# Other order tables for the two halves and the preparation of a four-layer cross-attention model

## The diff under test

The strings of `ORDER` for GpSimd, TensorE, ScalarE and VectorE are replaced. The table of the load queue (SP), the generators, their steps and their waits stay. Every strand keeps its own order; only the interleaving of `p`, `a` and `b` on each engine changes.

```diff
--- before.py
+++ after.py
@@ -110,26 +110,29 @@
 
 ORDER = {
     "POOL": (
-        "p a b a p b p49 b p a p23 a2 p a p b3 p7 a3 p a b3 a b a b2 a b a3 b a b2 a4 b3 a2 b4 "
+        "p2 a b a b p48 b p a p24 a p3 b a p3 b2 a2 p a3 b3 a b a b2 a b a2 p3 a b a b4 a b a3 b a2 b3 "
     ),
     "PE": (
-        "p3 a3 b3 a2 p3 b a b2 a b a b a b a b a2 b a b2 a6 b a b5 a b a4 b a b4 a b p3 b5 p2 a4 p b p2 b a p3 a "
-        "b p3 a b3 a2 b a2 b3 a7 b2 a6 b2 a8 b a3 b2 a4 b3 a2 b8 a p4 a2 b4 a b3 a2 b a2 b p2 a3 p4 a b a b2 p a5 "
-        "b a b2 p b a b a4 b a b p b a2 b a3 p a b5 a b2 p b a b3 a b2 p2 b5 p b a2 b a p b p b a2 b3 a6 b a2 b "
-        "a3 b a b2 a7 b a b4 a4 b a b2 a b a4 b a b5 a b a b a b5 a4 b7 a b a b a3 b4 a3 b3 a2 b2 a7 b4 a4 b5 a "
-        "b3 a3 b a2 b2 a b a b a3 b2 a9 b3 a2 b a7 b a b2 a3 b a7 b10 a2 b a b11 a7 b7 a2 b6 a b6 a2 b3 a b "
+        "p3 a3 b3 a p2 a p b a b2 a2 b3 a2 b a3 b a b2 a5 b a b6 a4 b a2 b4 a p b p3 b2 a b a b a p2 b a b p2 b p "
+        "a p a b3 p4 a b2 a4 b3 a b a b a7 p a b a3 b a b a b a5 b a3 p a b a p a b a b a3 b8 a p a2 b3 a b4 a2 p "
+        "b p a2 b a2 p3 a2 p b a b2 p a5 b a p a b2 a b a b a p a b a b3 a2 p a2 b a b a b4 a b p2 b a b2 a b3 p "
+        "b2 p b4 a2 b a p b2 a2 b3 p a4 b a4 b a3 b a b2 a7 b4 a b a4 b a b3 a4 b a2 b6 a2 b a b4 a b a3 b7 a b a "
+        "b a2 b4 a4 b2 a3 b3 a6 b3 a b a3 b4 a b3 a b a2 b a2 b3 a2 b a2 b2 a9 b a b a b2 a4 b a b a3 b a b a3 b4 "
+        "a3 b a2 b a b3 a2 b a b a2 b3 a b7 a b a4 b5 a b2 a b3 a b9 a b a b2 a b "
     ),
     "ACT": (
-        "p3 a2 b2 a b p a b a2 b2 a3 b3 a4 b4 a4 b5 p a b2 p a2 b p b a2 b2 a4 b2 a11 b8 a3 b3 a4 p a b3 a2 b a2 "
-        "b a2 b2 a4 b2 a b4 a b6 a2 b a2 b2 a b a2 b a3 b2 a4 b a3 b3 a4 b3 a b a b3 a b2 a2 b3 a b a2 b3 a2 b3 a "
-        "b2 a3 b a2 b a b2 a b a9 b a b a6 b a4 b3 a b2 a2 b5 a4 b8 a2 b2 a2 b6 a b2 a b5 "
+        "p3 a2 b2 a b a b a2 b a b a2 b3 a2 p b a2 b3 a2 b a b a b3 p a b p b a2 b2 a2 b4 a3 p a9 b2 a3 b6 a3 b3 "
+        "a2 p a3 b3 a3 b a3 b3 a4 b3 a b3 a b6 a3 b a b2 a b a2 b a3 b2 a3 b a3 b a b2 a2 b a2 b2 a b a b3 a b2 a "
+        "b2 a b a b a2 b3 a2 b3 a b2 a3 b a2 b a b2 a b a7 b a3 b a b a5 b3 a2 b2 a5 b5 a2 b3 a b2 a b a2 b4 a b a "
+        "b4 a b2 a b6 "
     ),
     "DVE": (
-        "p2 a3 b2 a b p5 b a5 p2 b4 p a b3 a2 b a2 b a b2 a3 b3 a4 b4 p2 b2 p2 a2 p2 b6 p a5 b a p a p b3 a b a2 "
-        "b3 a9 b a5 b3 a4 b5 a4 b a8 b4 a4 p2 a2 b2 a4 b2 a b3 a5 b2 a b3 a5 b4 a2 b2 a2 b10 a2 b p2 a b5 p a3 b3 "
-        "p b a4 b p b a2 b p b3 p a2 b2 a4 b2 a p a5 b2 a6 p2 b a b p a3 p a b5 a3 b5 a2 b3 a b3 a5 b a b a b a b "
-        "a3 b6 a b a3 b6 a3 b3 a b2 a2 b4 a4 b3 a2 b2 a2 b a5 b2 a b2 a11 b2 a3 b2 a3 b6 a4 b4 a3 b10 a8 b4 a3 b "
-        "a b5 a11 b8 a3 b7 a b3 a5 b4 a b a5 b3 a4 b a3 b a b3 a3 b2 a2 b3 a2 b5 a2 b a b10 a2 b6 a b a2 b2 "
+        "a b2 p a2 p2 b a p4 b a4 p a b4 a b a b2 a p b p a2 b a b2 a3 b2 a b a2 b a b4 p b p2 a2 p b3 p2 b3 a3 p "
+        "b a3 p a b2 a b2 a b a3 b2 a b2 a10 b3 a b a b a3 b2 a2 b a b a4 b a3 p a2 p a b2 a3 b2 a3 b a b a5 b2 a3 "
+        "b3 a b3 a3 b a2 b3 a b2 a3 b5 p b4 a b a b a p3 b5 a3 b p b3 a4 b p b2 a2 p b2 a b p a p a b3 a3 b a p a2 "
+        "b a3 b a6 p b a p b a3 b a b3 a b a2 b2 a b3 a2 b6 a5 b a b p a b2 a4 b6 a2 b a2 b6 a4 b5 a2 b4 a4 b3 a2 "
+        "b2 a2 b a5 b2 a b2 a9 b2 a5 b2 a3 b6 a4 b a b a b2 a b10 a8 b3 a4 b7 a11 b8 a2 b a b3 a b3 a2 b a b2 a b "
+        "a b3 a b a5 b3 a3 b a b2 a b a2 b a b a2 b a3 b5 a b a b3 a2 b10 a2 b4 a b a b2 a2 b2 "
     ),
     "SP": (
         "p5 a b "
```

## The computation

```python
x = x + tanh(g_xattn[0]) * L0_xattn(layernorm(x), ctx)          # relu projections, 16 heads
x = x + tanh(g_ffn[0])   * L0_ffn(layernorm(x))                 # gate and 8 selu experts, 128 -> 512 -> 128
x = x + tanh(g_xattn[1]) * L1_xattn(layernorm(x), ctx, adj, mask1)
x = x + tanh(g_ffn[1])   * L1_ffn(layernorm(x))                 # bit layer: rmsnorm, quantise, w1, gelu, again, w2
x = x + tanh(g_xattn[2]) * L2_xattn(layernorm(x), ctx, mask0)
x = x + tanh(g_ffn[2])   * L2_ffn(layernorm(x))                 # 8 silu experts, 128 -> 256 -> 128, rank-16 terms
x = x + tanh(g_xattn[3]) * L3_xattn(ctx, ctx, layernorm(x))     # one head of 64
x = x + tanh(g_ffn[3])   * L3_ffn(layernorm(x))                 # per head of 16: top 2 of 16 gelu experts
```

## The kernel as it stood

| | before |
|---|---|
| time, median of 3 runs | 276.0 us (273.8 to 276.0) |
| profiled execution | 276.79 us; span of its slowest core 274.9 us |
| spans of the 8 cores | 268.7 to 274.9 us |
| TensorE busy | 228.9 us, 83% |
| VectorE busy | 181.7 us, 66% |
| ScalarE busy | 135.6 us, 49% |
| GpSimd busy | 91.0 us, 33% |
| mean granted TensorE clock, slowest core | 0.870 of full |

### One profiled run, no edit

The page is one execution under the profiler, slowest core; times in us unless marked ns, Lnnn a source line. Parts: engine busy times, 40 slices in busy tenths (PEclk is TensorE's granted clock), DMA queues, the critical chain, the costliest instruction groups (busy, mean ns, idle before and its releaser), DMA issues.

```text
span 274.9 us, 5364 instructions; the slowest of 8 cores (268.7 to 274.9 us)
## 1 busy us (share of the span) xinstructions
PE 228.9 (83%) x1978; PEld 170.9 (62%) x1978; DVE 181.7 (66%) x610; ACT 135.6 (49%) x287; POOL 91.0 (33%) x127
## 2 busy tenths in 40 slices
PE   2857896999999999979925679789988867997996
PEld 1645575999998677756615455478976534452544
DVE  5757946297666968787586778776856357457423
ACT  2348931665645528653313679452212016559971
POOL 4823776999913159303031100000001020013330
PEclk9999997799999959995555799999999557589999
DMA  7629930289710020000000000000000000000000
GB/s 172 204 72 306 303 143 1 53 191 263 303 45 0 1 79 0 2 0 5 0 0 0 0 2 1 2 2 0 0 2 0 0 4 0 0 2 1 4 0 21
DMA packets 5738, 15.03 MB, mean 55 GB/s; under 512 B 672, under 2 KB 3360, under 8 KB 5152
## 3 DMA queue, kind: packets, MB, share of 16 engines
q1 hardware_dynamic: 5712, 14.69, 17.8%
HBM read 13.37 MB, written 0.13 MB: 49 GB/s over the span
## 4 chain that ended last, share of the span: by engine, by line
PE 62%; DVE 12%; ACT 11%; DMA 5%; issue 4%; SPq 3%; POOL 2%; DVEq 0%; POOLq 0%; ACTq 0%
PE ps L708 6%; PE ps L694 6%; PE ps L608 6%; PE ps L776 5%; DMA pack_l<-in_l 4%; PE ps L574 4%; PE ps L622 4%; PE ps L848 4%; PE ps L666 3%; ACT rl L981 3%; SPq L1563 3%; PE ps L763 3%; PE ps L835 3%; PE ps L545 2%; PE ps L550 2%
## 5 line engine op out<-in xcount | busy, mean ns | idle before, releaser
L427 POOL TENSOR_TENSOR rstd<-vare,minus_half 128x1 f32<-128x1 f32 x20 | 11.4, 570 | 129.9 <-DVE vare L1208 117.5
L981 ACT ACTIVATE rl<-ps,nm 128x256 f32<-128x256 f32 x96 | 38.8, 475 | 16.2 <-DVE nm L1242 12.9
L608 PE MATMUL ps<-pack_first,rl 128*128 128x128 f32 x192 | 31.6, 296 | 7.7 <-ACT rl L981 7.1
L608 PEld LDWEIGHTS ps<-pack_first,rl 128*128 128x128 f32 x192 | 22.0, 147 | 15.1 <-ACT rl L981 11.6
L1242 DVE CUSTOM_DVE_ANT_0 ps<-ps,pack_mask 128x256 f32<-128x256 f32 x64 | 25.4, 451 | 3.8 <-PE ps L595 3.7
L1088 ACT ACTIVATE pT<-ps,pack_ffn 128x512 f32<-128x512 f32 x32 | 21.0, 693 | 6.8 <-PE ps L835 6.6
L1257 DVE COPY pT<-ps 128x512 f32<-128x512 f32 x24 | 16.5, 687 | 8.0 <-PE ps L608 8.0
L708 PEld LDWEIGHTS ps<-xT,pack_l 128*128 128x128 f32 x144 | 20.6, 206 | 1.0
L1319 DVE SCALAR_TENSOR_TENSOR pT<-pT,rl 128x512 f32<-128x512 f32 x18 | 14.1, 800 | 10.1 <-ACT rl L1025 7.4
L595 PE MATMUL ps<-kS,qS 128*128 128x256 bf16 x96 | 18.0, 284 | 3.3 <-DMA kS<-kp 2.3
L708 PE MATMUL ps<-xT,pack_l 128*128 128x128 f32 x144 | 20.4, 288 | 0.0
(11 more groups left out here) (247 smaller groups left out, 467.4 us busy)
## 6 DMA issues: line engine op xcount, KB each, us to landing
pack_ffn<-in_ffn SPq DMA_DIRECT2D x1, 3140.0 KB, 17.6
pack_l<-in_l SPq DMA_DIRECT2D x3, 1024.0 KB, 10.7
pack_l<-in_l SPq DMA_DIRECT2D x3, 512.0 KB, 7.5
kS<-kp SPq DMA_DIRECT2D x36, 32.0 KB
pack_ffn<-in_ffn SPq DMA_DIRECT2D x1, 768.0 KB, 15.5
pack_att<-in_att SPq DMA_DIRECT2D x1, 641.0 KB, 14.8
pack_att<-in_att SPq DMA_DIRECT2D x1, 576.0 KB, 6.5
lora_home<-in_lora SPq DMA_DIRECT2D x3, 192.0 KB, 8.7
```

The source lines that it names most:

```text
L608: last = pe.transpose(bank(rot[n % 2], k * T, T), rl[h][:, n % 2, k * P:(k + 1) * P], W["ident"])
L981: ins = act.activation(rl[h][:, n % 2, k * S:(k + 1) * S], bank(rot[n % 2], k * S, S), ACT.Exp, bias=nm[h][:, g, j + k:j + k + 1], scale=- ...
```

## Expected

Bound by TensorE where it is busy in every microsecond (56 to 70 us), by latency in the narrow layers. 276.0 + 0.5 (later key transfers) - 2.0 (recovered idle) = 274.5 us, range 269 to 280 us.

## Timing with the edit

The edit cost 3.1% of the run time.

| | before | after |
|---|---|---|
| time, median of 5 runs each | 276.0 us (273.2 to 276.1) | 285.0 us (282.1 to 289.7) |
| ratio | | 1.0307, 95% interval 1.0249 to 1.0365 |
| profiled execution, span of its slowest core | 274.9 us | 287.0 us (core 6) |
| spans of the 8 cores | 268.7 to 274.9 us | 276.8 to 287.0 us |
| TensorE busy, slowest core | 228.9 us | 236.0 us |

The kernel became 3% slower, with the same 1,978 matmuls. The ratios leave out executions in which one die shows a lower granted clock or that took over 1.5% longer than the fastest of the same kernel, and the profiled execution of the changed kernel (288.9 us) is one of the second kind, with its two dies level at 0.861 and 0.866.

A forecast was written before the change was run, and what follows sets the result against it.

The forecast's parts named there:

- 6.2 us of GpSimd steps fit into its idle time and cost nothing.: Three last layer-3 weight steps move from 107 us into GpSimd's 10.76 us class-attention gap before 220.75 us, at no cost.
- the premise that, as no instruction is added or removed, only waits can change: Whole kernel: busy stretches keep their length; only waits at the head of a queue can change.
- The finer alternation recovers a fifth of the 11 us idle in the two narrow stretches, 2 us.: TensorE at 140 to 154 and 210 to 224 us: alternating the halves recovers 2 us of 11.0 us idle.
- the way to a slower kernel that the prediction named: One half's wait ahead of the other's ready work: 2.8 us more idle, 279.3 us; slower by over 1%: 0.25.
- The key transfers start 0.5 us later.: At the start, VectorE runs a 0.35 us normalisation and 0.15 us scalar step first, delaying key transfers and later weight loads.

## Looking back

### Why the prediction was wrong

The forecast was 274.5 us with 269 to 280 as its range; 285.0 us was measured, 3.1% slower than before.

**The main cause.** The new GpSimd order, with the later VectorE steps beside it, makes GpSimd's splitting of the layer-3 expert weights run at the same time as VectorE steps on the path that work in SBUF only. In the class attention, on every core, the scaling of the exponents took 2.3 us instead of 0.35 us, because it began 0.2 us after a 2.34 us GpSimd subtraction and ended with it. In the attention of layer 1, on two of eight cores and the slowest among them, a step of the query split took 2.46 us instead of 0.29 us beside the same kind of step. At the bit layer's norm of half 0, on every core, a third step took 1.04 us instead of 0.35 us beside a GpSimd cast. With this weight preparation left out of both versions, the new order cost 1.2% (0.6 to 1.8) instead of 3.1%; so the meetings are about 1.9 of the 3.1 points (an estimate, by the two intervals 1.1 to 2.7). GpSimd's load by itself is not the cause, as the old kernel without these steps took the same time (0.998). With only the three late GpSimd steps moved in the old kernel, the time rose by 1.0% (279.0 us against 276.6 us).

**"6.2 us of GpSimd steps fit into its idle time and cost nothing."** This is the step that failed. They did fit: the last one ended at 219.9 us and the next root began at 226.2 us. But the price was put by GpSimd's own gap, and not by what VectorE does during it. With it fell the premise that, as no instruction is added or removed, only waits can change: the scaling step itself became 2 us longer, without a wait before it. The Trainium skill states the rule in "SBUF — State Buffer", section "Who interferes with whom": VectorE and GpSimd share a pair of SBUF ports, whoever issues first holds it for the whole instruction, and the other is blocked; VectorE needs it for a copy, cast or `tensor_scalar` in a two-port mode, or with two SBUF inputs against a GpSimd step that reads SBUF. The traces agree on which steps meet: a `tensor_scalar`, a cast and a two-input `tensor_tensor`, all in SBUF, were held to the end of GpSimd's 2.34 us subtraction, while VectorE steps with an input in PSUM kept their 0.68 us beside the same GpSimd steps, as they did without them. They do not agree that the block always lasts for the whole instruction. Beside GpSimd's 2.85 us scalar step of the same preparation no VectorE step took over 1.2 us: a normalisation that began with it took 1.15 us for 0.35 us and ended 1.66 us before it, and steps of the query split ran in it in their normal 0.29 us.

**What a 2 us block costs.** 2 us would have been 0.7%. The old kernel with the three steps late lost 2.4 us, and its class attention of half 0 lengthened from 10.5 to 13.9 us. Behind the block TensorE is at the lower clock for longer: 20.5 us of half clock behind 200 us, against 13.7 (medians of the cores). In the attention of layer 1 it is plainer. Of the 30 cores with the new order in that attention whose granted clock was otherwise like the others' (four profiled executions: the changed kernel, the one with its late GpSimd steps put back, the one with the new order up to the class attention, and the one with it from 92 us on), the seven with a 2.46 us split step stayed at 1.2 GHz for 13.7 to 20.5 us in one piece from about 95 us on, and the 23 others for at most 10.2 us. In each of the four executions every such core ended later than all the cores without the block (283.7 and 287.0 us against 276.8 to 282.2 us in the changed kernel). The block came first: on all seven it began 6.7 to 8.1 us after the half clock did, within the length that the pieces of the other cores have too. And without the weight preparation that piece lasted at most 10.2 us on all eight cores with the new order. Since the metric is the slowest core, one or two such cores in eight are enough. This fits the 284.3 us of the kernel with only the late steps put back, whose class attention became 4 us shorter and in which three of the six comparable cores had the block.

**"The finer alternation recovers a fifth of the 11 us idle in the two narrow stretches, 2 us."** The sign was wrong. With the weight steps out of both versions, TensorE's idle time was 48.8 us with the new order and 45.6 us with the old (medians of the cores), and the order alone cost 1.2%. By parts: the new order in the first 94 us alone gave 0.997, in the class attention and head experts alone 0.996, and from 92 us to the end 1.010 (with one core's split blocked in that run); so what it costs arises, as far as parts add up, between 92 and 204 us. The norms agree: without the weight steps half 0 took 43.0 us from its norm for the attention of layer 1 to that of the bit layer, against 41.0 us with the old order. One item that may belong to it can be seen on TensorE in the changed kernel, core 5: the last low-rank merge (L553, 2.07 us at 1.2 GHz) had moved behind the bit layer's waits of TensorE (4.52 us idle before L739), where it stands ahead of half 0's next norm; that norm was written by 147.7 us, and its transposition started at 148.59 us:

```profile
143.30 0.61 PE L739 MATMUL ps<-ident_b,pT 128*128 128x128 bf16 x4 [4.52 <-DVE pT L1373]
...
146.58 2.07 PE L553 MATMUL ps<-lora_home 16*128 16x128 f32 x8
148.59 0.47 PE L563 MATMUL ps<-pack_first,xn 128*128 128x128 f32 x1
```

Before, that merge ran at 134.2 us, ahead of the idle stretch. This is the way to a slower kernel that the prediction named, a wait ahead of ready work, and it was priced at 279.3 us. The order alone is 276.0 x 1.012 = 279.3 us. That the two agree to the tenth is luck, with 0.6 to 1.8% as the interval, and the 3.2 us of new idle time are those of the whole kernel, where the price had put 2.8 us into two stretches of it. What lay outside the range was the blocked VectorE steps. How the remaining 1.2% divides over the single moves was not tried.

**"The key transfers start 0.5 us later."** By the medians of the cores they started at 8.8 us against 8.5 us (8.39 to 9.08 against 8.10 to 9.11 us), so half of it was there. With the new order in the first 94 us alone the time was 275.4 us against 276.0 us, so this term was not on the path to the end.

### What to carry to other kernels

A gap in GpSimd's own timeline is no free place: before a long GpSimd step that reads SBUF is put there, list the VectorE steps in it that touch only SBUF, and ask which of them the matmuls wait for. In these traces a block showed as a long VectorE instruction and not as a wait before it, so compare the duration of one step between two traces (or its smallest with its largest in one) before reading the waits. When the metric is the slowest of several cores, read the records of all of them: an event on two cores of eight set the time here, and hid the gain of mending another.

### What the runs showed of the hardware

- Beside GpSimd's 2.34 us subtraction (two inputs in SBUF), these VectorE steps, all in SBUF, lasted to its end whatever their own size: a scaling of 128x256 elements 2.31 us for 0.35 us, a subtraction of 128x128 elements 2.47 us for 0.29 us, a cast of 128x2 elements 2.00 us for 0.17 us. An index search of 128x8 elements kept its 0.16 us, and steps with an input in PSUM their 0.68 us.
- Beside a GpSimd cast of 1.04 us a normalisation of 128x128 elements took 1.04 us for 0.35 us. Beside GpSimd's 2.85 us scalar step it took 1.15 us and ended 1.66 us before it: by the recorded spans that step blocks for a part of its time only.
- A block of about 2 us in a stretch where TensorE was already at 1.2 GHz went with 13.7 to 20.5 us at that clock in one piece, against at most 10.2 us without it. The Trainium skill, "TensorE: Matmul & The Clock Gate", section "What's actually happening", says that the throttled clock is the default and that activity releases it; the windows of core 6 agree: in the changed kernel, with the block, TensorE was busy for 5.99 of the 7 us from 98 us and stayed at 0.50 to 112 us, and without the weight preparation it was busy for all 7.00 us and ran at 1.00 from 105 to 112 us.
- The same program met or missed the block from core to core by a difference of a microsecond or two in when the weights' DMA landed and when the split began (GpSimd's subtraction began at 101.4 to 105.1 us over the eight cores of the changed kernel).
